# Products of ones on TensorE at five of its waits in the second attention

## What was changed

Before the wait for the input of five steps (`score1.0:0`, `mix1:1`, `vrep1:0`, `turnx:1`, `qkv1:1`) TensorE claims the step's bank and multiplies `ones` by `ones` into it, 2, 4, 3, 6 and 2 times. Each product starts the bank anew, and so does the step's own first product, which overwrites them. In the steps of this kind the claim of the bank now stands ahead of the wait for the input; for the two `turno2` steps it stays directly ahead of it.

```diff
--- before.py
+++ after.py
@@ -116,6 +116,7 @@
         cmix:1 u.1:0 gate1:1 turng.0:0 g.0:1 turng.1:0 u.0:1 u.1:1 turng.0:1 g.1:1 down1:0 turng.1:1 down1:1""",
 }
 
+SPINS = {("score1", 0): 2, ("mix1", 1): 4, ("vrep1", 0): 3, ("turnx", 1): 6, ("qkv1", 1): 2}
 PARTS = {"up": 2, "sq": 2, "turns": 2, "gs": 2, "score1": 2, "soft1": 2, "turnp1": 2, "pT1": 2, "g": 2, "u": 2,
          "silu": 2, "turng": 2, "es": 2, "latw": 2, "kernels": CONDS}
 
@@ -891,8 +892,13 @@
         pe.wait_ge(S["x_in"], 16)
         pe.wait_ge(S["p3_in"], 16)
 
+        def spin(name, i, n, products):
+
+            claim(name, i, n)
+            for _ in range(products):
+                mm(bank(name, i, n), ones[:, 0:P], ones[:, :], start=True, stop=True)
+
         def turn_bf16(name, i):
-            claim(name, i)
             dst = bank(name, i)[:, 0:D // 2].bitcast(BF16)
             for q in range(Q):
                 last = turn(dst[:, q * P:(q + 1) * P], xq[:, i, q * P:(q + 1) * P], identb[:, :])
@@ -957,8 +963,8 @@
                 last.then_inc(S[name], 1)
             elif name in ("vrep0", "vrep1"):
                 src, width = (v0, HE0) if name == "vrep0" else (v1, P)
+                spin(name, i, 0, SPINS.get((name, i), 0))
                 after(pe, S, "v" + name[-1], i)
-                claim(name, i)
                 for b in range(BT):
                     last = mm(bank(name, i)[:, b * width:(b + 1) * width], vsel[:, b, :], src[:, i, :],
                               start=True, stop=True)
@@ -1068,19 +1074,22 @@
                                   False, m == M0 - 1)
                 last.then_inc(S["down"], 1)
             elif name == "mix1":
+                spin(name, i, 0, SPINS.get((name, i), 0))
                 after(pe, S, "x2", i)
-                claim(name, i)
                 mm(bank(name, i), rows[:, 1, tile], ones[:, :], start=True, stop=False)
                 mm(bank(name, i), mix[:, 1, i, :, :].rearrange("p b o -> p (b o)"), x[:, i, :], start=False,
                    stop=True).then_inc(S["mix1"], 1)
             elif name == "turnx":
+                spin(name, i, 0, SPINS.get((name, i), 0))
                 after(pe, S, "xq1", i)
                 turn_bf16(name, i)
             elif name == "qkv1":
+                spin("kv1", i, 0, SPINS.get((name, i), 0))
                 pe.wait_ge(S["bits_out"], len(MATRICES))
                 after(pe, S, "xqT", i)
                 for use, first, width in (("kv1", WK, 2 * P), ("q1", WQ, D)):
-                    claim(use, i)
+                    if use == "q1":
+                        claim(use, i)
                     for q in range(Q):
                         last = mm(bank(use, i)[:, 0:width], xqT[:, i, q, :], ternary[:, q, first:first + width],
                                   start=(q == 0), stop=(q == Q - 1))
@@ -1096,9 +1105,9 @@
                     last = turn(bank(name, i)[:, r * P:(r + 1) * P], rot[:, i, r * P:(r + 1) * P], ident[:, :])
                 last.then_inc(S["turnq"], 1)
             elif name == "score1":
+                spin(name, i, n, SPINS.get((name, i), 0) if n == 0 else 0)
                 after(pe, S, "km1", i)
                 after(pe, S, "qT1", i)
-                claim(name, i, n)
                 for b in (2 * n, 2 * n + 1):
                     last = mm(bank(name, i, n)[:, (b % 2) * KV * C:(b % 2 + 1) * KV * C], qT1[:, i, b * P:(b + 1) * P],
                               km1[:, i, b * KV * C:(b + 1) * KV * C], start=True, stop=True)
@@ -1134,6 +1143,7 @@
                     last = turn(bank(name, i)[:, r * P:(r + 1) * P], nrm[:, i, r * P:(r + 1) * P], ident[:, :])
                 last.then_inc(S["turno"], 1)
             elif name == "turno2":
+                claim(name, i)
                 after(pe, S, "xq2", i)
                 turn_bf16(name, i)
             elif name == "out1":
```

## The computation

```python
x = x + attn0(cond0(x));  x = x + ffn0(conv(x))
h = einsum('boi,bih->boh', agg_w, x) + agg_b[:, :, None]      # "mix1"
n = layernorm(h) * ln_w + ln_b
q, k, v = (bitlinear(n, W) for W in (Wq, Wk, Wv))             # act_quant(n) @ weight_quant(W).T
q, k = rope(q), rope(k)                                       # 32 heads of 16, 8 heads of k and v
attn = softmax(q @ k.T * scale)                               # within each batch row of 32 tokens
x = x + bitlinear(attn @ v, Wo)
x = x + ffn1(cond1(x))
```

## Baseline

| | |
|---|---|
| time, median of 3 runs | 164.49 us (163.7 to 165.07) |
| profiled execution: its own time | 163.33 us |
| span of the profiled execution, slowest core | 161.6 us (core 7), 2171 instructions |
| spans of cores 0 to 7 | 158.7, 158.3, 161.2, 158.3, 158.4, 158.7, 159.3, 161.6 us |
| mean granted TensorE clock of cores 0 to 7 | 0.989, 0.968, 0.965, 0.989, 0.989, 0.989, 0.989, 0.958 |
| busy on core 7 | PE 137.1 us (85%), DVE 87.1 (54%), ACT 67.0 (41%), POOL 62.9 (39%) |
| chain that ended last | PE 73%, DVE 14%, ACT 4%, issue 4%, DMA 3% |

### One profiled run, no edit

How to read it: one execution, slowest core, us unless ns; L and a number is a source line. 1 busy time by engine, 2 the same in 40 slices (tenths; PEclk the granted TensorE clock), 3 DMA queues, 4 the chain that set the end, 5 groups by cost and what they waited for, 6 DMA issues and landing times.

```text
span 161.6 us, 2171 instructions; the slowest of 8 cores (158.3 to 161.6 us)
## 1 busy us (share of the span) xinstructions
PE 137.1 (85%) x791; PEld 105.6 (65%) x791; DVE 87.1 (54%) x196; ACT 67.0 (41%) x139; POOL 62.9 (39%) x69
## 2 busy tenths in 40 slices
PE   0346999999999999969898595788699899999992
PEld 0335668777658858848686363467378779998780
DVE  0012101866649225789784959949957354920531
ACT  3052006354864699613763142544581242303010
POOL 4003002906899970041197426528000049630200
PEclk9999999999999999999999858659999999999999
DMA  5999999612337664000036233224200002000011
GB/s 151 317 289 277 344 326 339 221 42 77 112 89 218 177 209 121 0 2 0 0 88 165 95 110 85 91 83 132 113 4 0 0 2 69 0 0 0 0 65 65
DMA packets 6266, 18.09 MB, mean 112 GB/s; under 512 B 496, under 2 KB 752, under 8 KB 6128
## 3 DMA queue, kind: packets, MB, share of 16 engines
q1 hardware_dynamic: 5968, 15.69, 31.1%
q10 hardware_dynamic: 288, 2.27, 4.6%
HBM read 17.43 MB, written 0.52 MB: 111 GB/s over the span
## 4 chain that ended last, share of the span: by engine, by line
PE 73%; DVE 14%; ACT 4%; issue 4%; DMA 3%; DVEq 0%; ACTq 0%
PE psum L165 12%; PE psum L167 12%; PE psum L166 12%; PE psum L937 3%; DMA ternary<-in_pack 3%; PE psum L1014 3%; PE psum L913 2%; PE psum L909 2%; PE psum L1085 2%; PE psum L928 2%; PE psum L1074 2%; PE psum L864 2%; DVE arena L777 1%; DVE psum L609 1%; PE psum L949 1%
## 5 line engine op out<-in xcount | busy, mean ns | idle before, releaser
L356 POOL TENSOR_TENSOR w_low<-stage,w_high 128x512 fp32r<-128x512 f32 (+2 forms) x42 | 49.3, 1200 | 30.6 <-ACT w_high L396 30.3
L396 ACT ACTIVATE w_high<-stage 128x512 fp32r<-128x512 f32 (+2 forms) x42 | 23.1, 593 | 6.0 <-DMA stage<-in_g 2.6
L165 PE MATMUL psum<-w_high,h_split 128*128 128x448 f32 (+2 forms) x56 | 21.6, 385 | 0.0
L396 ACT ACTIVATE arena<-psum 128x512 f32<-128x512 f32 (+3 forms) x22 | 11.2, 516 | 24.1 <-PE psum L928 6.0
L167 PE MATMUL psum<-w_high,h_split 128*128 128x448 f32 (+2 forms) x56 | 20.3, 363 | 0.0
L166 PE MATMUL psum<-w_low,h_split 128*128 128x448 f32 (+2 forms) x56 | 20.3, 362 | 0.0
L390 POOL TENSOR_TENSOR arena<-arena,choice 128x448 f32<-128x448 f32 x4 | 3.7, 936 | 28.1 <-DVE choice L823 18.5
L165 PE MATMUL psum<-w_high,inner_split 128*128 128x512 f32 x30 | 11.9, 395 | 0.0
L167 PE MATMUL psum<-w_high,inner_split 128*128 128x512 f32 x30 | 11.8, 392 | 0.0
L166 PE MATMUL psum<-w_low,inner_split 128*128 128x512 f32 x30 | 11.8, 392 | 0.0
L165 PEld LDWEIGHTS psum<-w_high,h_split 128*128 128x128 f32 x56 | 10.6, 188 | 1.8 <-issue 0.7
(11 more groups left out here) (203 smaller groups left out, 287.2 us busy)
## 6 DMA issues: line engine op xcount, KB each, us to landing
bit_stage<-in_bits SPq DMA_DIRECT2D x1, 2560.0 KB, 25.0
stage<-in_up SPq DMA_DIRECT2D x4, 512.0 KB, 16.6
stage<-in_down SPq DMA_DIRECT2D x4, 512.0 KB, 3.8
stage<-in_g SPq DMA_DIRECT2D x4, 448.0 KB, 4.0
stage<-in_u SPq DMA_DIRECT2D x4, 448.0 KB, 3.6
tables<-in_pack ACTq DMA_DIRECT2D x1, 1718.0 KB, 12.3
stage<-in_d SPq DMA_DIRECT2D x3, 512.0 KB, 3.9
tables<-in_pack SPq DMA_DIRECT2D x1, 566.0 KB, 25.9
```

Of the source, the lines that this page charges most:

```text
L165: pe.matmul(out, lhs[0], rhs[0], start=start, stop=False)
L356: g.tensor_tensor(low, src, f32(high), ALU.subtract).then_inc(w_low, 1)
L396: copy = lambda dst, src, **k: a.activation(dst, src, ACT.Copy, **k)
```

## Expected

The prediction took the slowest core's chain in the second attention as the bound, with TensorE at low clock after waits for VectorE and ScalarE. From 164.49 us it took 2.4 of 2.8 us: about 162.1 us, range 160.4 to 164.2.

## Measured

Run time went down by 0.89%.

The kernel with the products takes 161.97 us (median of 20 runs) against 163.72 us for the kernel before (20 runs): 1.75 us or 1.1% by the medians. The ratio is 0.9911, with a 95% interval of 0.9886 to 0.9937.

A forecast was written before the change was run, and what follows sets the result against it.

The forecast's parts named there:

- where the low clock costs: Second attention, slowest core: mixing products lose 0.94 us, qkv1 0.76 us; with other steps of tile 0 about 3 us.
- that the products fit: Added products in TensorE's waits cost little: four take 0.92 us inside a wait of 1.39 us, six 1.4 us.
- the slowest cores should come to 158 to 159 us: With waits mostly filled the clock stays up; slowest core's span falls from 161.6 to about 158.8 us, 2.8 us in full.
- the start of the sum: Time of the kernel before, 164.49 us, from which 2.4 us of gain was subtracted to reach about 162.1 us.
- The outcome held most likely: Whole kernel faster by over 1%, chance 0.68; within 1% had 0.26 and slower by over 1% 0.06.
- The way to no gain: Dip moves to waits left empty, one core still loses 2 to 3 us, products delay the chain by tenths: 164.3 us.

## Afterwards

### Why the prediction was right in the time and too high in the gain

**The main cause.** The gain is the granted clock of TensorE, kept at full speed in the second attention by products that run in its waits. Before, one core had its mixing products at 1.2 GHz in 2.07 us instead of 1.13 and its q, k, v products, most of them at 1.2 GHz, in 2.22 instead of 1.46 us, and its stage (transpose of k of tile 0 to that of tile 1) took 20.3 us; after, all eight cores take 17.5 us. With the claims of the banks moved ahead of the waits and no product the kernel took 163.76 us beside 163.71 us for the kernel before, and the low stretches were there on all cores. So it is the products, not the new order of claim and wait.

**Right: where the low clock costs.** The prediction put the loss of the slowest core at about 3 us; it was 2.8 us in the stage (20.31 against 17.48) and 3.4 us to the end of the kernel. It said that part of the low stretches lies off the chain; four of the eight cores had a stretch of 3.4 us at half clock and lost nothing, as tile 1's norm ran on VectorE meanwhile and TensorE only waited less for it (0.55 us for 2.10). A fifth had a stretch as long, but on its q, k, v products, and lost 0.8 us in the stage. Over 34 runs of the kernel before, cores with a mean clock of 0.989 had a span of 158.4 us on average (132 of 272), those with 0.958 one of 162.35 us (17).

**Right: that the products fit.** The added products (two, four, three, six and two) were held to end within the waits. They did: a core without loss takes 17.48 us with and without them. This holds only where the clock is up. With the last three groups alone (11 products, ahead of the value repeat, the transpose of the normed rows and the q, k, v products) the clock had already fallen ahead of the second of these groups on all cores of the profiled run. On one core a transpose started 2.4 us after its input was ready. The kernel took 164.95 us, 1.2 us more than before by the medians and 0.7 us by the means; that it is slower than before is not clear of noise, that it gains nothing is.

**Wrong: "the slowest cores should come to 158 to 159 us".** This step set the gain at 2.8 us in full and 2.4 us taken. The slowest core came to 160.2 us in the profiled run and to 160.0 us on average of 18 runs. It took the spans of the undisturbed cores as the new floor for the slowest. But the cores enter the stage 2 us apart (87.2 to 89.2 us after), a distance that is there at 25 us, between the first and the last core made by the loads before it, and that never closes. In 18 runs after, the 106 cores with a clock above 0.995 have a mean of 158.8 us and a standard deviation of 0.8 us; if eight are drawn from them at random, the largest is 159.9 us on average, near the 160.0 us measured. Before, the mean of the slowest core was 161.8 us, with the low clock and a late start meeting in one of eight. The metric fell by 1.8 us in the mean, the mean core by 0.6 us only (159.5 to 158.9).

**Wrong, smaller: the start of the sum.** 164.49 us was the median of 3 runs of a kernel that spreads over 4 us; 20 runs gave 163.72. Subtracted from that, 2.4 us would have been 161.3 us. The time came out at 161.97 us, near the 162.1 us forecast, because the two errors cancel. The outcome held most likely, over 1% faster, was missed by the ratio: 0.9911 is within 1%, with 1% just inside its interval. By the medians of all runs the gain is 1.1%.

**The way to no gain** that the prediction named was that the low stretch moves to the waits left empty. Some of it does: 38 of 144 cores still have one, with spans 0.4 us longer in the mean, and the one in the profiled run, behind two empty waits, lost 1.0 us. The slowest core had one in 8 of 18 runs, but these took 161.92 us in the mean and the other ten 161.77 us. So it costs about 0.15 us, at most 0.5, and not the 2 to 3 us that this way would need. Six more products at four of the empty waits gave 161.79 us, no gain that the spread of the runs lets one see, and left 24% of the cores with a stretch.

**Which waits matter.** With products at the first two waits alone (ahead of the scores and of the mixing products) the mean was 162.64 us, where it is 163.59 us before and 161.84 us with all five, so half of the gain: the fall ahead of the mixing products was gone, but on four of the eight profiled cores the clock fell at the q, k, v products instead, which took up to 2.72 us for 1.46.

**Where the clock falls differs.** In one kernel it falls on some cores ahead of the mixing products and on others one or more waits later: cores 4 and 7 before started the stage both at 87.61 us, and one lost nothing and the other 2.8 us. The Trainium skill, TensorE: Matmul & The Clock Gate, section "What's actually happening", says that the gate's window is free-running and not reset when a kernel starts. That the same steps, started at the same time, meet the fall at different places agrees with it; no trace here shows the window itself. Its section "HAM oscillation — how this bites in real kernels" tells of a kernel whose clock falls in every wait for a DMA; here the waits were for VectorE and ScalarE, 0.7 to 2.1 us each with steps of 0.4 to 2.5 us between, and the clock fell at one or two of them.

### What to carry to other kernels

When one core of several falls to half clock, look at the stage core by core, from one marker row to the next, before pricing a cure: what a low stretch costs is read from the marker's distance, and the gain of the metric is the fall of the largest of (arrival + loss), not the loss of the worst core. Fill the waits from the first one on. A filler product is free only while the clock is up; one placed behind an unfilled wait can run at half speed on the chain. And where the clock falls on each core as if by chance, and a kernel's own times spread with it, take 20 runs before subtracting anything, and look at all of them.

### What the runs showed of the hardware that was not expected

- A wait is longer by 0.02 to 0.05 us if the claim of the bank, already met, is moved ahead of it (1.40 to 1.42, 0.88 to 0.93, 0.73 to 0.78 us), 0.13 us over the stage (17.48 to 17.61 us); with the products in the waits the stage is back at 17.48 us. The reason stays open.
- Filling nine of the waits did not hold the clock on every core: it still fell on 24% of the cores, on the profiled one after waits of only 0.2 to 0.5 us between products and steps. What sets this off stays open.
- The distance of 2.0 us between the first and the last core at the first mixing products is carried without change over the next 64 us (64.17 and 64.18 us). The first load had landed 1.55 us apart on these two.
